# Routing of the last six token tiles: running mask sums on DVE ahead of PE's rank products, and five second norms on GpSimd

### What does this kernel compute?

```python
x = x + xattn(layernorm(x), ctx)              # x: 4 x 512 rows of 512
h = layernorm(x)                              # the "second norm"
scores = softmax(h @ gate_w.T)                # 64 experts
topk_w, topk_idx = top_k(scores, 6)           # weights divided by their sum
pos = rank of each (row, choice) within its expert, in the order of the rows
valid = pos < CAP                             # CAP = 2 * 192 = 384
y = sum over the choices of topk_w * expert(h) for valid ones
x = x + y + shared_swiglu(h)                  # everything in float32
```

### What was edited?

Two edits. First, DVE adds the six masks up one after another, beginning with the carried count, and PE takes for each tile the triangle times the mask and the ones matrix times the running sum; the count per expert takes two products. Second, the norms of the last five tiles go from two places in ACT's slot 0 to the start of GpSimd's slot 0.

```diff
--- before.py
+++ after.py
@@ -629,7 +629,17 @@
             with_bo(TILES - 1)
             scatter(GROUP1 - 1)
 
+            def normal_last(j):
+                i = j - WAIT1
+                pool.wait_ge(rs_last, 1)
+                pool.wait_ge(wo_ready.sem, wo_ready.value(TILES - 1, 1))
+                pool.tensor_scalar(h2_of(j), xc[:, j % 5, :], K.rs_g[:, i:i + 1], K.shift_g[:, i:i + 1],
+                                   ALU.mult, ALU.add).then_inc(h2_ready.sem, 1)
+
             def side(slot, point):
+                if (slot, point) == (0, "rows"):
+                    for j in range(WAIT1, TILES):
+                        normal_last(j)
                 if point == "rows" and GROUP1 <= slot + 4 < TILES:
                     scatter(slot + 4)
             return side
@@ -1021,8 +1031,14 @@
                     dve.match_replace(L.rep[:, g, :], L.top[:, g, :], L.sco[:, g, :], -3.0)
                 dve.drain()
                 dve.reciprocal(K.sum_g[:], K.sum_g[:])
-                dve.tensor_scalar(L.mask, L.rep[:, :, 0:E], -2.5, None, ALU.is_lt).then_inc(mask_last, 1)
-                dve.drain()
+                dve.tensor_scalar(L.mask, L.rep[:, :, 0:E], -2.5, None, ALU.is_lt)
+                dve.wait_ge(carry_ready.sem, carry_ready.value(GROUP1 - 1, 1))
+                dve.tensor_copy(L.tmp[:, 0, :], carry[:, GROUP1 % 2, :])
+                dve.drain()
+                for g in range(GT - 1):
+                    dve.tensor_tensor(L.tmp[:, g + 1, :], L.tmp[:, g, :], L.mask[:, g, :], ALU.add)
+                    last_sum = dve.drain()
+                last_sum.then_inc(mask_last, 1)
                 dve.tensor_tensor(L.wn, L.sco[:, :, 0:E], wide(K.sum_g[:]), ALU.mult)
                 dve.drain()
 
@@ -1351,13 +1367,6 @@
                     last = act.activation(K.std_g[:, i:i + 1], mv2[:, j % 5, 1:2], ACT.Sqrt, bias=eps5[:])
                 act.drain().then_inc(std_last, 1)
 
-            def normal_last(j):
-                i = j - WAIT1
-                act.wait_ge(rs_last, 1)
-                act.wait_ge(wo_ready.sem, wo_ready.value(TILES - 1, 1))
-                act.activation(h2_of(j), xc[:, j % 5, :], ACT.Identity, bias=K.shift_g[:, i:i + 1],
-                               scale=K.rs_g[:, i:i + 1]).then_inc(h2_ready.sem, 1)
-
             def group_exp():
                 act.wait_ge(lg_ready, 1)
                 act.activation(L.sco[:, :, 0:E], L.lg, ACT.Exp)
@@ -1367,13 +1376,6 @@
                 here = (slot_no, point)
                 if here == (0, "gate"):
                     deviations_last()
-                elif here == (0, "high0"):
-                    normal_last(WAIT1)
-                    normal_last(WAIT1 + 1)
-                elif here == (0, "high1"):
-                    normal_last(WAIT1 + 2)
-                    normal_last(WAIT1 + 3)
-                    normal_last(WAIT1 + 4)
                 elif here == (0, "end"):
                     h2_turned(WAIT1)
                     h2_turned(WAIT1 + 1)
@@ -1772,16 +1774,11 @@
             def positions():
 
                 pe.wait_ge(mask_last, 1)
-                pe.wait_ge(carry_ready.sem, carry_ready.value(GROUP1 - 1, 1))
-                base = carry[:, GROUP1 % 2, :]
                 for g in range(GT):
                     pe.matmul(logits_g[:, g, :], upper[:], L.mask[:, g, :], start=True, stop=False)
-                    for i in range(g):
-                        pe.matmul(logits_g[:, g, :], ones[:], L.mask[:, i, :], start=False, stop=False)
-                    pe.matmul(logits_g[:, g, :], ones[:], base, start=False, stop=True)
-                for g in range(GT):
-                    pe.matmul(count_g, L.mask[:, g, :], ones[:, 0:1], start=g == 0, stop=False)
-                pe.matmul(count_g, base, ones[:, 0:1], start=False, stop=True).then_inc(pos_last, 1)
+                    pe.matmul(logits_g[:, g, :], ones[:], L.tmp[:, g, :], start=False, stop=True)
+                pe.matmul(count_g, L.mask[:, GT - 1, :], ones[:, 0:1], start=True, stop=False)
+                pe.matmul(count_g, L.tmp[:, GT - 1, :], ones[:, 0:1], start=False, stop=True).then_inc(pos_last, 1)
 
             def side(slot_no, point):
                 here = (slot_no, point)
```

### What did one profiled run look like?

How to read it: one execution, slowest core, us unless ns; L and a number is a source line. 1 busy time by engine, 2 the same in 40 slices (tenths; PEclk the granted TensorE clock), 3 DMA queues, 4 the chain that set the end, 5 groups by cost and what they waited for, 6 DMA issues and landing times.

```text
span 1799.8 us, 36496 instructions
## 1 busy us (share of the span) xinstructions
PE 1729.6 (96%) x12110; PEld 1583.7 (88%) x12110; DVE 1092.2 (61%) x2166; ACT 1028.9 (57%) x1879; POOL 743.2 (41%) x711
## 2 busy tenths in 40 slices
PE   4799999999999989999999999999999999999997
PEld 3588888888888889999999999999999999999986
DVE  6555556777667553433666666666666666666645
ACT  3567766666545452222566666666666666666645
POOL 6513222334223220142155555554554555555533
PEclk8989999999899999999999999999999999999978
DMA  5533433333322422312477777767777777777765
GB/s 179 151 112 100 117 106 95 118 97 94 98 71 78 164 99 91 119 37 72 153 223 210 237 211 212 235 206 214 229 211 217 222 212 222 227 204 229 224 176 171
DMA packets 149083, 289.89 MB, mean 161 GB/s; under 512 B 29198, under 2 KB 66318, under 8 KB 139648
## 3 DMA queue, kind: packets, MB, share of 16 engines
q1 hardware_dynamic: 116112, 238.21, 40.5%
q0 software_dynamic: 32880, 50.51, 13.4%
HBM read 243.73 MB, written 64.52 MB: 171 GB/s over the span
## 4 chain that ended last, share of the span: by engine, by line
PE 86%; DVE 4%; issue 4%; ACT 3%; POOL 1%; DVEq 1%; DMA 1%; SPq 0%; ACTq 0%; POOLq 0%
PE ps L2392 36%; PE ps L2410 19%; PE ps L1446 7%; PE ps L1454 5%; PE ps L1427 4%; PE ps L2375 3%; PE ps L1417 3%; PE ps L1443 2%; PE ps L1469 1%; PE ps L2714 1%; PE ps L1402 1%; PE ps L1463 1%; DVE nmax L645 1%; DVEq L647 1%; ACT gu_hi L2611 0%
## 5 line engine op out<-in xcount | busy, mean ns | idle before, releaser
L2142 POOL DMA_INDIRECT out<-y,ids_s x128 | 204.7, 1599 | 281.4 <-ACT y L2273 256.5
L2392 PE MATMUL ps<-xt_hi,gu_hi 128*128 128x256 f32 (+1 forms) x1920 | 313.9, 285 | 0.0
L2392 PE MATMUL ps<-xt_lo,gu_hi 128*128 128x256 f32 (+1 forms) x1920 | 299.9, 278 | 0.0
L2392 PE MATMUL ps<-xt_hi,gu_lo 128*128 128x256 f32 (+1 forms) x1920 | 299.2, 278 | 0.0
L2177 DVE TENSOR_TENSOR gu_lo<-raw_gu,gu_hi 128x1408 fp32r<-128x1408 f32 x132 | 214.5, 1625 | 113.9 <-ACT gu_hi L2174 107.8
L2392 PEld LDWEIGHTS ps<-xt_hi,gu_hi 128*128 128x128 f32 (+1 forms) x1920 | 259.6, 180 | 6.9
L1106 ACT ACTIVATE prob<-ps 128x512 f32<-128x512 f32 x256 | 152.1, 596 | 197.4 <-PE ps L1427 175.6
L2392 PEld LDWEIGHTS ps<-xt_lo,gu_hi 128*128 128x128 f32 (+1 forms) x1920 | 252.2, 179 | 0.0
L2392 PEld LDWEIGHTS ps<-xt_hi,gu_lo 128*128 128x128 f32 (+1 forms) x1920 | 251.8, 179 | 0.0
L2122 POOL DMA_INDIRECT xg<-h_rows,ids_g x128 | 192.5, 1504 | 119.7 <-POOL ids_g L2117 50.6
L2230 ACT ACTIVATE h_hi<-h 128x256 fp32r<-128x256 f32 (+1 forms) x240 | 100.4, 418 | 226.1 <-DVE h L2299 225.6
(11 more groups left out here) (305 smaller groups left out, 3032.1 us busy)
## 6 DMA issues: line engine op xcount, KB each, us to landing
raw_gu<-in_w_gu SPq DMA_DIRECT2D x71, 1408.0 KB, 8.0
raw_d<-in_w_d SPq DMA_DIRECT2D x71, 512.0 KB
raw_d<-in_w_d SPq DMA_DIRECT2D x71, 192.0 KB
qs<-qk_rows SPq DMA_DIRECT2D x192, 64.0 KB
ks<-qk_rows SPq DMA_DIRECT2D x192, 64.0 KB
xa<-in_x SPq DMA_DIRECT2D x16, 256.0 KB, 3.0
qk_rows<-k_hi SPq DMA_DIRECT2D x16, 256.0 KB, 2.2
qk_rows<-k_lo SPq DMA_DIRECT2D x16, 256.0 KB, 2.5
```

Source lines behind the costliest of these rows:

```text
L2142: pool.indirect_dma_start(out=out, out_offset=bass.IndirectOffsetOnAxis(B.ids_s[:, p, k:k + 1], 0), in_=B.y[:, p, k, :], in_offset=None, b ...
L2392: last = pe.matmul(gu_banks(c, m)[half], w[:, p, half, d, o:o + m], x[:, x_p, d, 0:W], start=i == 0, stop=i == len(steps) - 1)
```

### What were the times without the change?

| what | value |
|---|---|
| median of 3 runs | 1804.43 us (1799.68 to 1820.91) |
| profiled execution | 1801.53 us, span 1799.8 us |
| PE / DVE / ACT / POOL busy | 96% / 61% / 57% / 41% |
| 645 to 658 us (slot 0, start of slot 1) | PE busy 12.82 of 13.00 us, granted clock 1.00 |
| 658 to 662 us | PE busy 0.04 of 4.00 us, granted clock 0.87 |
| 662 to 667 us | PE busy 5.00 of 5.00 us, granted clock 0.50 |
| 667 to 672 us | PE busy 5.00 of 5.00 us, granted clock 0.92 |
| 672 to 1715 us | PE busy throughout, granted clock 1.00 |
| PE's waits from 640 to 900 us | one, 4.1 us, for ACT's h2T |

### What happened to the run time?

Change in run time: -0.67%.

| | before | after |
|---|---|---|
| median, 16 runs each | 1804.39 us | 1790.38 us |
| ratio to the kernel before | 1 | 0.9933, 95% interval 0.9911 to 0.9954 |
| profiled execution's span | 1799.8 us | 1788.4 us |
| PE busy, instructions | 1729.6 us, 12110 | 1719.5 us, 12070 |
| rank block, from its first product to the turning products behind it | 709.18 to 716.16 = 6.98 us | 701.14 to 704.19 = 3.05 us |

The ratio is worth 12.1 us (8.3 to 16.1), and the two medians differ by 14.0 us. The medians keep the slow runs of the kernel before (1820.91 and 2551.78 us here, one of 1821.73 us among the 34 further down); the ratios and the comparison at one clock leave them out. The forecast was 1795 us. The changed kernel stands inside the range, 4.6 us faster than the likeliest case.

What follows compares the result with a forecast made beforehand. The prediction took PE's own stream as the bound around both edits. It summed 4.1 us for the rank block and 4.6 us for the norms to 8.7 us, 1804.4 to 1795.7, and predicted 1795 us, range 1788 to 1803 us.

Steps and rivals of the forecast that it cites:

- the moved norms: Five last norms, ACT to GpSimd: counted as 4.6 us, from a shorter PE wait and a granted clock that may stay up.
- What bounds the kernel: PE's own stream around both edits: from 667 us on it never waits, so what leaves that stream leaves the time.
- The rank block: On PE: 30 of 54 wide instructions (3.4 to 3.8 us) and 10 of 14 narrow (0.6 to 0.7) go, about 4.1 us.
- DVE's price for it: Before the rank block: a copy and five dependent 128x64 adds on DVE, estimated 1.5 us, fitting into the slack.
- The wait of slot 1: PE's 4.14 us wait for ACT's first turned-tile copy: copy about 3.3 us earlier, PE idle some 0.8 us.
- The clock: Behind PE's wait, granted clock 0.50 from 662 to 667 us: if the short gap keeps it up, another 1.5 us returns.
- How it was added up: 4.1 + 4.6 = 8.7 us off 1804.4 gives 1795.7, a little less because the profiled execution stands 3 us under the median.
- GpSimd: Idle near slot 0: about 1.25 us per 128x512 pass, two norms by 651.5 us, PE wanting them near 654 us.
- The way to a slower kernel: GpSimd needs some 5 us per norm, fifth ready near 674 us, PE idle, about 1816 us; no separate chance given.

### Why was the prediction right, and where a term was short?

The measured 1790.38 us (ratio 0.9933) lie within 1788 to 1803 us, and the direction was right. The forecast of 1795 us came from a gain of 8.7 us, 4.1 for the shorter rank block and 4.6 for the moved norms; the traces show 10.3 us. One term of the sum was too small. That the median fell further still, by 14.0 us, is no merit of the sum: the rest is not traced to the change.

- **What bounds the kernel.** The prediction said that behind slot 1 PE never waits, so that whatever leaves PE's stream leaves the time. It held: the 11.97 us that the changed kernel is ahead at the end of its rank block (716.16 against 704.19 us) are still 11.97 us a thousand microseconds later, when the same product near the end of the experts starts at 1714.40 and 1702.43 us. Of these 11.97 us, 1.67 us had come about ahead of slot 0, where the change touches nothing.
- **The rank block.** Predicted 4.1 us, from removing 30 of 54 wide and 10 of 14 narrow PE instructions; measured 3.93 us (6.98 against 3.05 us). With the shorter rank block alone, and the norms left on ACT, it took 3.04 us.
- **DVE's price for it.** Predicted 1.5 us inside the slack; it is 1.7 us (a copy and five dependent adds), and PE asks for the sums 5.5 us after they are ready. No wait came of it.
- **The wait of slot 1.** Predicted: ACT, rid of 3.7 us of norms ahead of the copy, leaves PE 0.8 us idle instead of 4.14. Measured 0.61 us. The prediction also had DVE's weight cuts move with ACT's, and they did: the copy stands behind a cut of the down weights on ACT, their low part and the activation on DVE, and a rounding on ACT, and all of it came 3.54 us earlier. That it is ACT's time and not GpSimd's delivery was shown by the changed kernel with five unused passes put back on ACT: the wait was 4.12 us again, and the kernel took 1803.60 us, with GpSimd's norms as early as ever.
- **The clock.** This is the term that was mis-sized. The prediction gave "another 1.5 us" to products that would no longer run at a granted clock of 0.50. It is 2.84 us. The kernel before, with nothing changed but 16 unused products filling PE's wait, kept its clock at 1.00 and reached the rank block 2.84 us earlier. The prediction had the rows for it: a granted clock of 0.50 from 662 to 667 us and of 0.92 over the next 5 us, which is 0.8 us more at 0.50. That makes 5.8 us of work at half clock, of which half, 2.9 us, is to be won; the first products of the next chunk carry what lies behind the gate products. The Trainium skill, page "TensorE: Matmul & The Clock Gate", section "What's actually happening", says that a hardware block sets this clock by how busy PE has been, with 1.2 and 2.4 GHz as its two states. The traces here agree: the clock was 0.50 behind a wait of 4.1 us, and 1.00 behind one of 0.6 us and behind the wait that was filled with products.
- **How it was added up.** The prediction's own parts for the norms, 4.14 - 0.8 = 3.3 us of wait and 1.5 us of clock, make 4.8 us and not the 4.6 it counted. It then went from 1795.7 down to 1795 us because the profiled run stood 3 us under the median; that is no reason, since the gain was read as differences within that one profile. Neither step moves the forecast by more than 0.7 us.
- **GpSimd.** Predicted some 1.25 us for a norm, taken from its two-operand pass over the same size; four of the five took 0.77 us and one 2.16 us. Both norms that PE wants first were ready 3.4 us ahead of it. The way to a slower kernel that the prediction named, 5 us for each norm and some 1816 us, had no row behind its 5 us and did not come.

**The main cause.** PE was the engine that set the time, and 10.3 us left its path: 3.93 us of rank products that DVE's sums made needless, 3.53 us of waiting for ACT's copy of a turned tile, and 2.84 us that half clock behind that wait had cost. With the norms alone moved, the kernel took 1792.66 us (ratio 0.9951). With the rank edit alone it took 1802.45 us (ratio 0.9993, an interval of 0.9969 to 1.0017 that doesn't settle it by itself); with a straight line put through each kernel's runs, time against mean granted clock, and both lines read at a clock of 0.975, it stood 4.7 us under the kernel before, with an error of 0.5 us.

**What stays open.** The ratio is worth 12.1 us and the medians differ by 14.0; the traced causes sum to 10.3. The interval (8.3 to 16.1 us) covers that, and so does the swing of the first phase's clock told below. The three kernels whose clock did not fall behind that wait (norms alone, whole change, wait filled) did have the higher mean clocks over their runs, 0.9784 to 0.9795, against 0.9719 to 0.9756 for the three in which it did. The 6.8 us at 0.50 (661.0 to 667.8 us in the kernel before) account for 0.0019 of that mean (6.8 x 0.5 / 1800), of 0.0054 between the two groups, so a part is left; whether it is chance was not tried.

### What carries over to other kernels?

Price a wait of PE together with what follows it: read the granted clock behind the wait and add what the products there lose. Such a wait can be shortened by taking time from the engine that feeds the awaited operand, even where that engine is busy just 57% of the time, and here that was worth more (6.37 us) than removing 40 PE instructions (3.93 us). If the true effect is a few microseconds and the runs swing by twenty, compare the traces from one landmark to the next, and compare times at the same mean clock.

### What did the runs show of the hardware that was not expected?

**The clock of the first phase differs from run to run.** The first phase, which neither edit touches, reached the first gate products of slot 0 at 661.27 us in the trace with the rank edit alone and at 644.43 us in the one with the norms alone. A window of each shows a part of the 16.8 us (busy us and instructions of PE, PEld, DVE, ACT and POOL, then granted clock, DMA share, GB/s):

```profile
500.00:600.00 100.00, 97.47 (x620) 85.36 (x619) 63.33 (x170) 49.71 (x84) 27.92 (x36) 0.89 0.30 86
```

```profile
500.00:600.00 100.00, 96.72 (x661) 84.36 (x660) 67.36 (x187) 53.51 (x93) 30.09 (x39) 0.97 0.40 126
```

PE is busy 97% in both, at a granted clock of 0.89 and 0.97; from 400 to 500 us the clock is 0.91 and 1.00. Among 33 runs of the kernel before, the mean clock went from 0.967 to 0.983 and the time from 1790.80 to 1813.48 us. Such a swing is larger than the 3.9 us of the rank edit, which is why its median could not show them. What sets this clock from one run to the next was not found.

**DVE and GpSimd got into each other's way.** The norms of GpSimd, the line's own view in the changed kernel (duration in ns, least, median and most):

```profile
L636 POOL TENSOR_SCALAR h_last<-xc,rs_g,shift_g x5: 767/769/2162, 647.4 to 652.0; 128x512 f32<-128x512 f32 x5
```

DVE in the same kernel and stretch:

```profile
648.54 0.65 DVE L2301 TENSOR_TENSOR h_lo<-h,h_hi 128x256 fp32r<-128x256 f32 x1
...
649.72 1.62 DVE L2174 TENSOR_TENSOR gu_lo<-raw_gu,gu_hi 128x1408 fp32r<-128x1408 f32 x1 [0.52 <-ACT gu_hi L2171]
...
652.15 0.85 DVE L2301 TENSOR_TENSOR h_lo<-h,h_hi 128x256 fp32r<-128x256 f32 x1 [0.48 <-ACT h_hi L2227]
```

One of the five took 2162 ns instead of 769, and with the norms alone moved one took 2157 ns. In that stretch DVE ran one subtraction with both inputs in SBUF (gu_lo, the low part of the gate/up weights, 1.62 us from 649.72 us), whose length did not change. In the changed kernel with five unused passes put on ACT that subtraction came at 655.14 us, when the last norm was nearly done (GpSimd ended at 655.37 us), and the longest norm took 936 ns. The other way round, two of DVE's subtractions for the low part of the activation (h_lo), 0.42 us each undisturbed, took 0.65 us (from 648.54 us) and 0.85 us (from 652.15 us) beside GpSimd. The Trainium skill, page "SBUF — State Buffer", section "Who interferes with whom", says that a DVE instruction with two SBUF inputs contends with a GpSimd instruction that reads SBUF, since they share a read port. These rows agree. It cost the kernel nothing here, since neither was awaited.
